# Delta programs reordered, shared MoE units split around the routed ones, loads moved into norms, last norm by pairs inside the FFN

## The edit

In the MoE the shared units of the first 8 tiles stay ahead of the routed tiles, and those of the last 8 come behind them; a group's gathered rows are added after the 6th, 10th and 14th of these units, and the last group's at the end. The second gathered row goes to the part of XT that is free by then and to a new buffer.

`norm_phase` gets a `prefetch`: SyncE loads there the gate inputs and the first two heads' weights (ln2), and the FFN weights (ln3). `delta_tables` is gone: its loads are there, its masks, matmuls and first chain are a prologue of the engines' delta programs, and its decays and beta come at the start of period 1. Y is not cleared; the first head copies into it.

In the delta programs, gates moves from GpSimd to ScalarE (slot 4). Xs has two buffers, blocks_in waits for two solve steps less and stands ahead of solved_out, and the flush ahead of the root. turn_blocks moves from slot 10 to 12, copy_blocks from 11 to 13, the z projections from 12 and 14 to 10 and 13, merge32_left from 13 to 14 (both halves in one bank, copied by one operation in slot 15), merge32_right from 15 to 0 of the next period (copied in slot 1), merge64_left from 1 to 2, merge64_right from 4 to 6, copy_gated of slot 6 to 5 and of slot 10 to 9.

In the FFN the loops are written out, the down products of a block come after the next block's first two up products, and the last norm is done by pairs of tiles (`average`, `finish`) with an output DMA for each pair.

```diff
--- before.py
+++ after.py
     nc = c.nc
-    UNITS_S = [(t, EXPERTS + s) for t in range(NT) for s in range(SHARED_PARTS)]
-    N_S = len(UNITS_S)
-    N_U = N_S + ROUTED_TILES
+    EARLY_TILES = NT // 2
+    shared_units = lambda tiles: [("shared", t, s) for t in tiles for s in range(SHARED_PARTS)]
+    UNITS = (shared_units(range(EARLY_TILES)) + [("routed", i, 0) for i in range(ROUTED_TILES)]
+             + shared_units(range(EARLY_TILES, NT)))
...
+    OUTPUTS = [x[0:2] for x in UNITS if x[0] == "routed" or x[2] == SHARED_PARTS - 1]
+    OUT_NO = {x: i for i, x in enumerate(OUTPUTS)}
     REST = INTER - P
     GROUPS = 4
+    COMBINE_AT = [N_U - SHARED_PARTS * (NT - EARLY_TILES) + x for x in (6, 10, 14)]
     AHEAD = 6
...
+            def combine(g):
+                tiles = range(g * NT // GROUPS, (g + 1) * NT // GROUPS)
+                dve.wait_ge(gathered[g], 16 * 2 * len(tiles))
+                for t in tiles:
+                    dve.wait_ge(s["y_copied"], OUT_NO["shared", t] + 1)
+                    last = dve.scalar_tensor_tensor(c.Y[:, t, :], back(0, t), top[:, t, 0:1], c.Y[:, t, :],
+                                                    ALU.mult, ALU.add)
+                linked(last)
+                for t in tiles:
+                    last = dve.scalar_tensor_tensor(c.Y[:, t, :], back(1, t), top[:, t, 1:2], c.Y[:, t, :],
+                                                    ALU.mult, ALU.add)
+
...
-            per = NT // GROUPS
-            for t in range(NT):
-                if t % per == 0:
-                    dve.wait_ge(gathered[t // per], 16 * 2 * per)
-                dve.wait_ge(s["y_copied"], t + 1)
-                linked(dve.scalar_tensor_tensor(c.Y[:, t, :], back[0][:, t, :], top[:, t, 0:1], c.Y[:, t, :], ALU.mult, ALU.add))
-                dve.scalar_tensor_tensor(c.Y[:, t, :], back[1][:, t, :], top[:, t, 1:2], c.Y[:, t, :], ALU.mult, ALU.add)
...
+                if u in COMBINE_AT:
+                    combine(COMBINE_AT.index(u))
+            combine(GROUPS - 1)
...
+            for i in range(N_PAIRS):
+                sp.wait_ge(s["added"], i + 1)
+                rows = out[PAIR * P * i:PAIR * P * (i + 1), :].rearrange("(t p) d -> p t d", p=P)
+                sp.dma_start(rows, c.X[:, PAIR * i:PAIR * (i + 1), :]).then_inc(s["stored"], 16)
+            sp.wait_ge(s["stored"], 16 * N_PAIRS)
...
+            def down(b, q):
+                t = TB * b + q
+                pe.wait_ge(s["hidden_done"], FT * (b + 1))
+                pe.wait_ge(s["dequantised"], 3)
+                if t >= 2:
+                    pe.wait_ge(s["y_scaled"], t - 1)
+                for m in range(FT):
+                    last = pe.matmul(y_ps[t % 2][:, 0:D], ht[b % 2][:, m, q * P:(q + 1) * P], wd[:, m, :],
+                                     start=(m == 0), stop=(m == FT - 1))
+                last.then_inc(s["y_done"], 1)
+
+            for b in range(NB + 1):
+                for m in range(EARLY if b < NB else 0):
+                    up(b, m)
+                if b:
+                    for q in range(TB):
+                        down(b - 1, q)
+                for m in range(EARLY, FT if b < NB else 0):
+                    up(b, m)
 
...
+            def average(i):
+                for t in range(PAIR * i, PAIR * (i + 1)):
+                    dve.wait_ge(s["y_scaled"], t + 1)
+                    dve.bn_stats(stats[:, t, :], c.Y[:, t, :]).then_inc(s["counted"], 1)
+                for t in range(PAIR * i, PAIR * (i + 1)):
+                    dve.wait_ge(s["counted"], t + 1)
+                    last = dve.bn_aggr(mv[:, t, :], stats[:, t, :])
+                last.then_inc(s["averaged"], 1)
+
+            def finish(i):
+                dve.wait_ge(s["averaged"], i + 1)
+                dve.wait_ge(s["rooted"], i + 1)
+                for t in range(PAIR * i, PAIR * (i + 1)):
+                    last = dve.tensor_scalar(normed[:, t, :], c.Y[:, t, :], mv[:, t, 0:1], rstd[:, t:t + 1],
+                                             ALU.subtract, ALU.mult)
+                last.then_inc(s["normalised"], 1)
+                dve.wait_ge(s["normalised"], i + 1)
+                tiles = slice(PAIR * i, PAIR * (i + 1))
+                dve.tensor_tensor(c.X[:, tiles, :], c.X[:, tiles, :], normed[:, tiles, :], ALU.add
+                                  ).then_inc(s["added"], 1)
+
...
+            for b in range(NB + 1):
+                for m in range(EARLY if b < NB else 0):
+                    hidden(b, m)
+                if b:
+                    for i in (2 * b - 2, 2 * b - 1):
+                        scale_y(PAIR * i)
+                        scale_y(PAIR * i + 1)
+                        average(i)
+                for m in range(EARLY, FT if b < NB else 0):
+                    hidden(b, m)
+                    if b and m < EARLY + 2:
+                        finish(2 * b - 2 + m - EARLY)
+            finish(N_PAIRS - 2)
+            finish(N_PAIRS - 1)
...
+        def load_first(sp):
+            sp.dma_start(w_ab, a["w_ab"]).then_inc(ab_in, 16)
+            sp.dma_start(gate_bias[:, 0, :], a["dt_bias"].broadcast_to([P, HV])).then_inc(ab_in, 16)
+            sp.dma_start(gate_bias[:, 1, :], a["a_log"].broadcast_to([P, HV])).then_inc(ab_in, 16)
+            sp.dma_start(tab["norm_w"], a["norm_w"]).then_inc(ab_in, 16)
+            for kh in range(2):
+                load_weights(sp, kh)
+                load_w_out(sp, kh)
+
...
             def blocks_in(p):
                 sp.wait_ge(s["lm_out"], 64 * (p + 1))
                 if p:
-                    sp.wait_ge(s["solve_step"], SOLVE_STEPS * p)
+                    sp.wait_ge(s["solve_step"], SOLVE_STEPS * p - AFTER_L)
                 for cq in range(4):
...
 
...
                 front, prep, merge, late = quads_of(n)
                 if prep is not None:
                     blocks_out(prep)
+                    blocks_in(prep)
                 if merge is not None:
                     solved_out(merge)
-                if prep is not None:
-                    blocks_in(prep)
-                if merge is not None:
                     solved_in(merge)
                 if n % NQ == NQ - 1 and n >= 2 * NQ - 1 and n + 1 < N_QUADS:
...
                     for b in range(2):
                         a_, b_ = slice(64 * b, 64 * b + 32), slice(64 * b + 32, 64 * b + 64)
-                        last = pe.matmul(IB[b][b_, m * BLK:(m + 1) * BLK], lm[a_, m, b_], Yt[a_, m, a_],
+                        last = pe.matmul(IB[0][b_, m * BLK:(m + 1) * BLK], lm[a_, m, b_], Yt[a_, m, a_],
                                          start=True, stop=True)
                 last.then_inc(s["merge_mm"], 1)
...
+
+            def gate_sums():
+                pe.wait_ge(s["masks_done"], MASK_STEPS)
+                pe.wait_ge(s["gate_link"], 6)
+                for bank, mask in zip(sums, ("upto", "after", "ones")):
+                    last = pe.matmul(bank, tab[mask], flat(tab["g"]), start=True, stop=True)
+                last.then_inc(s["summed"], 1)
+
+            gate_inputs()
             for n in PERIODS:
                 front, prep, merge, late = quads_of(n)
...
                     if front is not None and slot in (5, 7, 9, 11):
                         project(front, (slot - 5) // 2)
                     if merge is not None:
-                        if slot == 10:
+                        if slot in (10, 13):
+                            project_z(n, merge, (10, 13).index(slot))
+                        if slot == 12:
                             turn_blocks(n, merge)
-                        if slot == 13:
+                        if slot == 14:
                             merge32_left(merge)
-                        if slot in (12, 14):
-                            project_z(n, merge, (slot - 12) // 2)
-                        if slot == 15:
-                            merge32_right(merge)
                     if late is not None:
-                        if slot == 1:
+                        if slot == 0:
+                            merge32_right(late)
+                        if slot == 2:
                             merge64_left(late)
-                        if slot == 4:
+                        if slot == 6:
                             merge64_right(late)
 
         @block.scalar
...
+            def gates(n):
+                kh, q = head_of(n)
+                if n:
+                    act.wait_ge(s["d_mm"], 2 * n)
+                else:
+                    act.wait_ge(s["gate_link"], 6)
+                    act.wait_ge(s["masks_done"], MASK_STEPS)
+                for ch in range(QC):
+                    for h in range(VH):
+                        last = act.activation(gu[:, VH * ch + h, :], tab["upto"], ACT.Copy,
+                                              scale=tab["g"][:, QC * q + ch, VH * kh + h:VH * kh + h + 1])
+                last.then_inc(s["gu_done"], 1)
+
...
                         silu_z(late, 1)
```

(46 more changed lines are left out.)

451 lines of the change are left out of this document (238 added, 213 removed).

## The program it belongs to

```python
def step(state, inp):
    q_t, k_t, v_t, g_t, b_t = inp
    state = state * jnp.exp(g_t)[:, :, None, None]
    kv_mem = jnp.einsum('bhd,bhde->bhe', k_t, state)
    delta = (v_t - kv_mem) * b_t[:, :, None]
    state = state + jnp.einsum('bhd,bhe->bhde', k_t, delta)
    out_t = jnp.einsum('bhd,bhde->bhe', q_t, state)
    return (state, out_t)
```

## Baseline

| | us |
|---|---|
| median of 3 runs | 4187.24 (4181.97 to 4188.72) |
| profiled execution | 4183.59 |
| its span, first to last instruction | 4181.5 |
| TensorE busy | 3618.9 (87%) |
| VectorE busy | 2931.2 (70%) |
| ScalarE busy | 2120.8 (51%) |
| GpSimd busy | 2030.2 (49%) |
| mean granted TensorE clock | 0.944 |

### Profiler output for the unedited kernel

The page is one execution under the profiler, slowest core; times in us unless marked ns, Lnnn a source line. Parts: engine busy times, 40 slices in busy tenths (PEclk is TensorE's granted clock), DMA queues, the critical chain, the costliest instruction groups (busy, mean ns, idle before and its releaser), DMA issues. The chain is left out here.

```text
span 4181.5 us, 70003 instructions
## 1 busy us (share of the span) xinstructions
PE 3618.9 (87%) x22926; PEld 2255.5 (54%) x22926; DVE 2931.2 (70%) x7042; ACT 2120.8 (51%) x5444; POOL 2030.2 (49%) x4615
## 2 busy tenths in 40 slices
PE   7999999994991579999999999999999999998396
PEld 3233333333550356666666666666666666666253
DVE  6888888814224468777878787778787877786513
ACT  2366666650230345566556655665566556654110
POOL 2000000001203277777778777777777777776100
PEclk9799999985995689999999999999999999999798
DMA  3100000003231011111111111011111111111000
GB/s 111 50 16 16 16 21 12 1 3 131 100 90 45 29 26 38 28 29 37 28 38 30 27 38 38 19 38 38 29 29 37 38 28 29 38 28 21 32 0 20
DMA packets 271516, 148.62 MB, mean 36 GB/s; under 512 B 222273, under 2 KB 250946, under 8 KB 269890
## 3 DMA queue, kind: packets, MB, share of 16 engines
q1 hardware_dynamic: 268098, 135.88, 12.3%
q0 software_dynamic: 3072, 8.39, 0.6%
HBM read 102.30 MB, written 41.68 MB: 34 GB/s over the span
## 5 line engine op out<-in xcount | busy, mean ns | idle before, releaser
L1705 POOL TENSOR_TENSOR dl_blocks_tmp<-dl_blocks_l,dl_blocks_x 128x60 f32<-128x60 f32 (+24 forms) x1984 | 732.3, 369 | 332.6 <-DMA dl_blocks_l<-lm_dram 191.9
L1710 POOL TENSOR_TENSOR dl_blocks_x<-dl_blocks_x,dl_blocks_tmp 128x60 f32<-128x60 f32 (+24 forms) x1984 | 698.7, 352 | 155.4
L569 DVE TENSOR_REDUCE part_max<-mx 128x1 f32<-128x512 f32 x1024 | 636.6, 682 | 80.9 <-PE mx L425 80.8
L501 ACT ACTIVATE normed_t<-sc 128x1024 f32<-128x1024 f32 x512 | 496.3, 1021 | 221.3 <-PE sc L438 221.1
L1874 DVE SCALAR_TENSOR_TENSOR dl_conv<-dl_raw,dl_weights,dl_conv 128x512 f32<-128x512 f32 x768 | 571.7, 772 | 17.3 <-ACT dl_conv L1638 10.8
L1428 PE MATMUL prep<-normed_t,dl_weights 128*128 128x512 f32 x1024 | 486.6, 599 | 19.4 <-DMA dl_weights<-in_w_delta 16.6
L425 PE MATMUL mx<-k_t,q_t 96*128 96x512 bf16 x1024 | 374.8, 401 | 16.0 <-DVE part_max L569 8.8
L1637 ACT ACTIVATE dl_raw<-prep 128x512 f32<-128x512 f32 x256 | 153.1, 598 | 441.0 <-PE prep L1428 441.0
L406 POOL TENSOR_TENSOR v_staged<-v,v_bias 128x256 f32<-128x256 f32 x16 | 11.5, 721 | 691.9 <-PE o_ps L450 691.9
L1777 DVE SCALAR_TENSOR_TENSOR dl_r<-rec_a,t_neg_decay,dl_v_scaled 128x128 f32<-128x128 f32 x512 | 156.0, 346 | 242.0 <-PE rec_a L1497 239.7
L1533 PE MATMUL gate_y_ps<-dl_w_out,dl_gated_t 128*128 128x256 f32 x1024 | 271.2, 387 | 44.4 <-ACT dl_gated_t L1593 44.4
(11 more groups left out here) (271 smaller groups left out, 7703.2 us busy)
## 6 DMA issues: line engine op xcount, KB each, us to landing
dl_blocks_l<-lm_dram SPq DMA_DIRECT2D x256, 128.0 KB, 2.7
dl_weights<-in_w_delta SPq DMA_DIRECT2D x16, 776.0 KB, 4.4
lm_dram<-dl_lm SPq DMA_DIRECT2D x256, 32.0 KB, 1.7
xs_dram<-dl_blocks_x SPq DMA_DIRECT2D x256, 32.0 KB, 2.0
dl_inverse_t<-xs_dram SPq DMA_DIRECT2D x256, 32.0 KB, 2.2
qk_dram<-k_t SPq DMA_DIRECT2D x16, 384.0 KB, 2.5
k_t<-qk_dram SPq DMA_DIRECT2D x96, 64.0 KB, 2.2
q_t<-qk_dram SPq DMA_DIRECT2D x96, 64.0 KB, 2.2
```

What stands on the lines that cost most here:

```text
L501: act.activation(probs[:, e % 2, u * 2 * BQ:(u + 1) * 2 * BQ], flat(sc[u][:, :, :]), ACT.Exp, scale=float(DH) ** -0.5).then_inc(s["exp_don ...
L569: dve.reduce_max(part_max[:, t % NT, x[2]:x[2] + 1], bank_of(x)[:, :], AX.X).then_inc(s["ring_read"], 1)
L1705: pool.tensor_tensor(out, L[:, 0:i, i].unsqueeze(1).broadcast_to([P, NM - c0, i]), Xs[:, c0:NM, i:i + 1].broadcast_to([P, NM - c0, i]), AL ...
L1710: pool.tensor_tensor(Xs[:, c0:NM, 0:i], Xs[:, c0:NM, 0:i], out, ALU.add).then_inc(s["solve_step"], 1)
```

## Expected

GpSimd's solve loop through SyncE's DMA issues was taken to set the delta period of 37.99 us. Gains 98 + 2 + 33 + 34 + 15.5 + 3 + 26.8 = 212 us off 4183.59 gave 3971, median 3974; range 3888 to 4040.

## On the chip

New time over old: 0.9406, so faster.

The changed kernel takes 3937.97 us (median of 4 runs, 3933.87 to 3942.70) against 4187.98 of the kernel before (4 runs beside them, 4181.97 to 4190.13): the ratio is 0.9406, 95% interval 0.9389 to 0.9422. Forecast was 3974, range 3888 to 4040. The profiled execution has a span of 3932.0 us, 249.5 less than before; the forecast's sum was 212.

What follows compares the result with a forecast made beforehand.

Steps and rivals of the forecast that it cites:

- rival A: Whole kernel: the forecast itself, 3974 us, its own range 3945 to 4003; chance 0.57.
- The loop through SyncE: Steady delta: GpSimd's rows, root and flush, two SyncE issues and L's landing, 38.1 us, alone give the period of 37.99.
- (b): Steady delta: moves costing nothing; gates on ScalarE 2.1 to 2.5 us, merge moves about 1.8 us less ahead of the residual.
- (c): Steady delta: the inverse's path takes 12.8 us, turn_blocks at slot 12 allows 14.2; its 55.9 us wait goes, 1.4 spare.
- (d): Steady delta, slot 15: TensorE newly waits 1.3 to 1.4 us a period for copy_gated, queued behind copy_blocks, table load, silus.
- Rival B: Steady delta: no new wait, as ScalarE has time overall; 82 us more gained, 3892 us; chance 0.16.
- The period: Steady delta: TensorE's own queue of 35.04 us plus 1.35 of new waiting gives 36.4 us, a gain of 98 us.
- Rival C: Steady delta: GpSimd still sets the period, its rows slowed beside VectorE; 4035 or 4072 us; chance 0.15 for both.
- Rival E: Steady delta: slower by SyncE's queue, solved_out behind blocks_in, the inverse landing late in all 61 periods; 4200 us; chance 0.03.
- Rival D: Edges fall short, by 1.2 GHz at all restarts or later gathers: 3990 us; chance 0.09.
- Edges: Stages outside steady delta: MoE 33 us, gate tables 34, delta's drain 2, FFN start 15.5, down stretches 3, tail 26.8.
- gate tables: Start of delta: matmuls 7 us at full clock, first projection copy 37 us sooner, 3 lost before period 1; gain 34.

Runs made afterwards that it cites:

- e3: Changed kernel with SyncE's old order (blocks_out, solved_out, blocks_in, solved_in), earlier release of L and two Xs buffers kept: 4011.35 us (0.9565).
- e4: Changed kernel with gates back on GpSimd behind the norm as one operation, the eight taken off ScalarE: 3938.02 us (0.9389).
- e5: Changed kernel with turn_blocks back at slot 10, behind the z projection that stands there now: 4122.21 us (0.9856).
- e1: Changed kernel with ScalarE's slot-14 copy of the gated tile moved up to slot 13, behind copy_blocks, ahead of table load and silus: 3900.69 us (0.9302).
- e9: e8 with GpSimd's root of slot 0 moved from behind the flush to ahead of row 5: 3873.47 us (0.9239).
- e6: Changed kernel with all 32 shared units ahead of the routed ones and all four groups of additions at the end: 3970.72 us (0.9480).
- e7: Changed kernel with the FFN weight loads issued in the FFN, behind the norm, not during it: 3950.61 us (0.9434).
- e2: Changed kernel with ScalarE's slot-14 copy of the gated tile moved down, behind the first silu of z: 4036.33 us (0.9625).
- e8: e1 with GpSimd's root of slot 12 moved from behind row 12 to ahead of row 16: 3957.76 us (0.9453).
- e10: e1 with GpSimd left alone and VectorE's gated tile of slot 2 made at slot 3: 3997.06 us (0.9540).

## Review

### Why the prediction was right, and where it was off

It forecast faster, by rival A, and A is what the rows show. Point by point:

**The loop through SyncE as cause of the period.** Right, and shown by e3: the old order alone brings 1.24 of the 2.09 us a period back, with two buffers and the earlier release of L still in.

**(b), moves at no cost.** Right: 2.44 us of gates on ScalarE (forecast 2.1 to 2.5), no wait of TensorE there; e4 measures zero for the move. The part on the moved merges was not tried by itself.

**(c), the inverse.** Right: from the first issue of lm at 2292.29 to the last of the inverse at 2303.56 are 11.3 us, 12.8 with the forecast's 1.5 for the landing, and TensorE turns the blocks at 2306.55, so some 1.5 us were to spare where 1.4 was forecast; at slot 10 the wait is 1.64 us (e5).

**(d), the new wait.** Right in place, cause and size: 1.27 us at slot 15 for 1.35, behind exactly the queue named. Rival B, no new wait, is out. What the prediction did not see is what stood behind this wait: with it gone (e1) 0.8 us of the 1.3 came back, and moving GpSimd's two roots (e9) gains 0.56 of that.

**The period.** This term was mis-sized: 36.4 forecast, 35.90 measured. The idle part was right (2.95 to 1.35 forecast, 1.36 measured), which by itself is the 98 us. The step that failed is "next is TensorE's own queue of 35.04 us": busy time was taken as fixed, and it fell to 34.54, 0.50 x 61 = 30.5 us, nearly the whole miss of 37. Work did not go away. What is booked as busy did, and most of it ahead of the waits. In the kernel before, four products stand right ahead of the wait for the inverse of the earlier trace rows:

```profile
2535.05 0.61 PE L1517 MATMUL rec_b<-dl_v,dl_attn 128*128 128x128 f32 x4
```

From one start to the next such a product takes 0.11 us; the last, with nothing behind it, is booked with 0.275. So 0.165 us at the head of each wait stand as busy. The kernel before has three such waits a period, 0.49 us; the changed kernel has one, behind a small product, 0.08. That is 0.4 of the 0.50 us, by an estimate from the records of single products.

The rest is pauses inside the queue, too short to be listed as idle, which went both ways. By line with mean ns, the line that fell most and the one that rose most, before:

```profile
L1513 PE MATMUL rec_a<-dl_v,dl_k_tok 128*128 128x256 f32 x486 | 163.5, 418 | 0.0
...
L1533 PE MATMUL gate_y_ps<-dl_w_out,dl_gated_t 128*128 128x256 f32 x963 | 253.6, 386 | 43.4 <-ACT dl_gated_t L1593 43.4
```

and after:

```profile
L1539 PE MATMUL rec_a<-dl_v,dl_k_tok 128*128 128x256 f32 x486 | 151.6, 394 | 5.5 <-DVE dl_v L1882 5.5
...
L1559 PE MATMUL gate_y_ps<-dl_w_out,dl_gated_t 128*128 128x256 f32 x961 | 265.8, 399 | 76.1 <-ACT dl_gated_t L1639 76.1
```

An estimate from the traces of ten kernels (before, after and all runs but e6 and e7): the shortest time that each pair of neighbouring products takes from start to start (the lowest 5% over all but e2, whose clock falls), added up over a period, is 33.0 us in every one of them. On top of it stand short pauses, 1.54 us before and 1.46 after (1.72 in e1, 1.71 in e9), and the booked tails of the products ahead of waits, 0.49 before and 0.08 after. So the kernels differ in busy time with the same products in each: 34.54 us per period in the changed one, 34.55 in e4, 34.71 in e9, 34.78 in e3; e8 with 34.97 and e5 with 35.26 have some 0.3 us of low clock in it. (The Trainium skill, Perfetto Trace Analysis, "Identifying the Most-Contended Engine", warns against reading from matmul busy time how close TensorE is to its limit, since pipelined products look smaller in the trace. The warning holds here, but the error has the other sign: busy time is 1.5 us and more a period above that estimate.) What each short pause waits for stays open, and no run took them away one by one.

**Rival C, GpSimd slows down.** Not here: the operations of a row take 372 and 357 ns after and 371 and 353 before. But the mechanism is real: in e8 and e10 the rows slow down by 2 us and more a solve, at periods of 36.22 and 36.82 us. GpSimd does not set the period alone there, since it still waits 1.2 us for L ahead of a solve, in the mean. **Rival E** had the right lever too: at slot 10 nearly three quarters of the gain are gone (e5). **Rival D** is out: the edges gave 121.9 us for 114.3.

**Edges.** MoE, FFN and tail each came within 2.1 us, and e6 and e7 confirm the causes of the first two. In the tail's sum the terms add up to 7.7 us and not 7.9, and the 2.2 us given for 128 KB is the profile page's median for 32 and 64 KB, where 128 KB has 2.7; the tail measured 6.6. TensorE reached the first routed turn at 1081.4, not 1078.5, so the gap there was 1.80 us and not 4.8; the gathers started at 1227.5 for 1229.8. In the gate tables two errors cancelled. The 64 matmuls took 12.66 us and not 7: "after 1 us idle, so I take full clock" was wrong, since the granted clock was 0.56 from 1323 to 1336 us, after a norm in which TensorE was busy for 2.87 of the last 5 us. The first projection copy, at 1346.48 for 1412.76, is 31.2 us better once the MoE's 35.1 are taken off, not 37. From there to the first key norm 3.3 us more were lost, and the two start-up periods gave 9.1 back, from 67.3 to 58.2 us; the sum had counted the new period only from the third key norm on.

### What to carry to other kernels

A wait that the busiest engine shows names the last link; the period is found by adding up one whole loop through the queues of the others, DMA issues too. When the bound is removed, take the next engine's busy time as an upper bound, since its short pauses and the head of each listed wait are counted in it, and ask at once what stands queued behind the next wait: the same reordering of one small copy was worth 37 us alone and 64 with two roots moved, and one root alone made it worse. Small operations that only feed another engine's queue are worth moving to where their input is ready, but e8 moved one of two there and lost 57 us: such a move has to be measured with what it shifts.
